# One Trainium2 kernel of four gated residual blocks: attention queries copied out of PSUM by ScalarE with their bias and selected in SBUF, and weight remainders moved to other places of VectorE's program

### What does this kernel compute?

```python
x = x + tanh(g_xattn[0]) * linear_cross(layernorm(x), ctx_1024, ...)
x = x + tanh(g_ffn[0])   * quantized_ffn(layernorm(x), ...)
x = x + tanh(g_xattn[1]) * cross_attention(ctx_1024, layernorm(x), ...)
x = x + tanh(g_ffn[1])   * L1_ffn(layernorm(x), ...)          # the change is in here

# L1_ffn: mixture of attention heads, then mixture of experts; S = 256, D = 256, HD = 128
def _moa(x, ...):                         # EA = 8 heads, the 2 best of each position are used
    gates = _topk_gates(x @ gate_w, KA)
    q = (jnp.einsum('bsd,edh->bseh', x, q_w) + q_b) * HD ** (-0.5)
    k = x @ k_w + k_b
    v = x @ v_w + v_b
    scores = jnp.einsum('bqeh,bkh->beqk', q, k)
    rel_s = jnp.einsum('bqeh,rh->beqr', q, rel_table)
    scores = scores + jnp.take_along_axis(rel_s, rel_idx[None, None], axis=-1)
    p = jax.nn.softmax(scores, axis=-1)
    ctx = jnp.einsum('beqk,bkh->bqeh', p, v)
    out = jnp.einsum('bqeh,ehd,bqe->bqd', ctx, o_w, gates)
    return out + jnp.einsum('bqe,ed->bqd', gates, o_b)

def _moe_ffn(x, ...):                     # EF = 16 experts, the 2 best of each position are used
    gates = _topk_gates(x @ gate_w, KF)
    h = jax.nn.relu(jnp.einsum('bsd,edh->bseh', x, w1) + b1)
    out = jnp.einsum('bseh,ehd,bse->bsd', h, w2, gates)
    return out + jnp.einsum('bse,ed->bsd', gates, b2)
```

### Which lines change?

Queries: ScalarE copies each head's query from PSUM into SBUF (`qsel` for head 0, a ring of three buffers `qe` for the others) and adds the head's bias, which now lies with HD along the partitions; VectorE selects from these buffers, the last head in two halves. The transposes of the one-hot choices, the bias products, their split on GpSimd, and the bias sum on VectorE are gone. Remainders: GpSimd no longer makes one for w2; VectorE makes three of w2 and one of w1 where it made three and two, the second of w1 after the softmax, and the fourth of w2 between the two halves of the output sums. The key product moves ahead of the relative products, the copy of the keys ahead of that of the relative scores, and two `warm` products ahead of the value products go.

```diff
@@ -313,7 +312,8 @@
                 sp.dma_start(lnp[:, n, :], a[name]).then_inc(ld_p, 16)
             for dst, name in ((gw, "attn_gate_w"), (kw, "k_w"), (vw, "v_w"), (gw2, "ff_gate_w")):
                 sp.dma_start(dst[:], a["L1_ffn_" + name]).then_inc(ld_p, 16)
-            for dst, name in ((qb, "q_b"), (ob, "o_b"), (b2, "ff_b2")):
+            sp.dma_start(qb[:], a["q_bT"]).then_inc(ld_p, 16)
+            for dst, name in ((ob, "o_b"), (b2, "ff_b2")):
                 sp.dma_start(dst[:], a["L1_ffn_" + name]).then_inc(ld_p, 16)
             sp.dma_start(kb[:], a["L1_ffn_k_b"].rearrange("(h a) -> h a", a=1)).then_inc(ld_p, 16)
...
@@ -445,11 +445,9 @@
             pool.wait_ge(ld_qo, 32)
             pool.wait_ge(o_own, 2)
             pool.wait_ge(o_q, KF)
-            nc.gpsimd.tensor_scalar(qwh[:], qw[:, :, SPLIT_Q * HD:], 1.0, 0.0, ALU.mult, ALU.add)
-            nc.gpsimd.tensor_scalar(qbh[:], qb[:], 1.0, 0.0, ALU.mult, ALU.add).then_inc(q_lo, 1)
+            nc.gpsimd.tensor_scalar(qwh[:], qw[:, :, SPLIT_Q * HD:], 1.0, 0.0, ALU.mult, ALU.add).then_inc(q_lo, 1)
             pool.wait_ge(q_lo, 1)
-            nc.gpsimd.tensor_tensor(qwl[:, :, SPLIT_Q * HD:], qw[:, :, SPLIT_Q * HD:], qwh[:].bitcast(F32), ALU.subtract)
-            nc.gpsimd.tensor_tensor(qbl[:], qb[:], qbh[:].bitcast(F32), ALU.subtract).then_inc(q_lo, 1)
+            nc.gpsimd.tensor_tensor(qwl[:, :, SPLIT_Q * HD:], qw[:, :, SPLIT_Q * HD:], qwh[:].bitcast(F32), ALU.subtract).then_inc(q_lo, 1)
             for t in range(TB):
                 pow_half(rs2[:, 0, t:t + 1], ve2[:, 0, t:t + 1], c_var, t + 1, tail_rstd)
             for t in range(TB):
@@ -473,8 +471,6 @@
                 pool.wait_ge(e_split, 2 * k + 1)
                 nc.gpsimd.tensor_tensor(w1l[:, k, FIRST_HALF], w1[:, k, FIRST_HALF], w1h[:, k, FIRST_HALF].bitcast(F32), ALU.subtract)\
                     .then_inc(e_split, 1)
-            pool.wait_ge(e_hi, 1)
-            nc.gpsimd.tensor_tensor(w2l[:, 0:4], w2[:, 0:4], w2h[:, 0:4].bitcast(F32), ALU.subtract).then_inc(e_split, 1)
             for t in range(TB):
                 pow_half(rs2[:, 0, t:t + 1], ve2[:, 0, t:t + 1], n_var, t + 1, tail_rstd)
 
...
@@ -893,28 +889,33 @@
             gating([ps[:, 4, EA * t:EA * t + EA] for t in range(TB)], EA, top, tidx, tif, td, te, tden, gj, hot, ghot, G, None,
                    m_log, m_d, m_e, m_gate)
 
-            for e in range(EA):
-                dve.wait_ge(m_qmm, e + 1)
-                data = query(e).unsqueeze(1).to_broadcast([P, 2, S])
-                if e == 0:
-                    ins = nc.vector.tensor_copy(qsel, data)
-                else:
-                    dve.wait_ge(m_mask, e)
-                    dve.wait_ge(m_qsel, e)
-                    ins = nc.vector.copy_predicated(qsel, mask[:, e].bitcast(U16), data)
-                ins.then_inc(m_qsel, 1)
-            dve.wait_ge(m_qsel, EA)
-            dve.wait_ge(m_qbmm, 1)
+            for e in range(1, EA - 1):
+                dve.wait_ge(m_mask, e)
+                dve.wait_ge(m_qe, e + 1)
+                if e > 1:
+                    dve.wait_ge(m_qsel, e - 1)
+                nc.vector.copy_predicated(qsel, mask[:, e].bitcast(U16), qe[:, e % 3, :].unsqueeze(1).to_broadcast([P, 2, S]))\
+                    .then_inc(m_qsel, 1)
+            dve.wait_ge(m_mask, EA - 1)
+            dve.wait_ge(m_qe, EA)
+            dve.wait_ge(m_qsel, EA - 2)
             for j in range(2):
-                nc.vector.tensor_tensor(qT[:, j, :], qsel[:, j, :], bank2(5)[:, j, :], ALU.add).then_inc(m_qT, 1)
-            for n in range(1, EF // 4):
+                nc.vector.copy_predicated(qsel[:, j], mask[:, EA - 1, j].bitcast(U16), qe[:, (EA - 1) % 3, :]).then_inc(m_qsel, 1)
+
+            def w1_low(k):
+                dve.wait_ge(e_hi, EF // 4 + k + 1)
+                nc.vector.tensor_tensor(w1l[:, k, SECOND_HALF], w1[:, k, SECOND_HALF], w1h[:, k, SECOND_HALF].bitcast(F32), ALU.subtract)\
+                    .then_inc(e_low, 1)
+
+            def w2_low(n):
                 g4 = slice(4 * n, 4 * n + 4)
                 dve.wait_ge(e_hi, n + 1)
                 nc.vector.tensor_tensor(w2l[:, g4], w2[:, g4], w2h[:, g4].bitcast(F32), ALU.subtract).then_inc(e_low, 1)
-            for k in range(KD):
-                dve.wait_ge(e_hi, EF // 4 + k + 1)
-                nc.vector.tensor_tensor(w1l[:, k, SECOND_HALF], w1[:, k, SECOND_HALF], w1h[:, k, SECOND_HALF].bitcast(F32), ALU.subtract)\
-                    .then_inc(e_low, 1)
+
+            w2_low(0)
+            w2_low(1)
+            w2_low(2)
+            w1_low(0)
             dve.wait_ge(m_kvmm, 2)
             nc.vector.tensor_tensor(val, ps[:, 0, 0:2 * HD].rearrange("p (k h) -> p k h", k=2),
                                     vb[:].unsqueeze(1).to_broadcast([P, 2, HD]), ALU.add).then_inc(m_v, 1)
@@ -939,6 +940,7 @@
                 for j in range(2):
                     nc.vector.tensor_scalar(pm[:, j, t, :], pm[:, j, t, :], mrz[:, 2 * t + j:2 * t + j + 1], None, ALU.mult)\
                         .then_inc(m_p, 1)
+            w1_low(1)
 
             for t in range(TB):
                 dve.wait_ge(m_pv, t + 1)
@@ -954,6 +956,8 @@
 
 
             for t in range(TB):
+                if t:
+                    w2_low(3)
                 dve.wait_ge(m_omm, t + 1)
                 dve.wait_ge(m_inner, t + 1)
                 then(nc.vector.tensor_tensor(inner[:, t, :], inner[:, t, :], ps[:, 4 + t, 0:D], ALU.add))
@@ -1185,19 +1189,44 @@
             nc.scalar.copy(mTh[:], mT).then_inc(q_hi, 1)
             act.wait_ge(m_d, 1)
             nc.scalar.activation(te, td, ACT.Exp).then_inc(m_e, 1)
-            for i, e in enumerate(MASK_ORDER):
+
+            def query_out(e):
+                act.wait_ge(m_qmm, e + 1)
+                if e == 0:
+                    out_, in_ = qsel, query(0).unsqueeze(1).to_broadcast([P, 2, S])
+                else:
+                    out_, in_ = qe[:, e % 3, :], query(e)
+                if e > 3:
+                    act.wait_ge(m_qsel, e - 3)
+                nc.scalar.activation(out_, in_, ACT.Identity, bias=qb[:, e:e + 1]).then_inc(m_qe, 1)
+
+            def mask_out(i):
                 act.wait_ge(m_maskmm, i + 1)
-                nc.scalar.copy(mask[:, e], bank2(6 + i % 2)).then_inc(m_mask, 1)
-                if i == 3:
-                    act.wait_ge(m_hturn, 1)
-                    nc.scalar.copy(hotT[0:EA, :], ps[0:EA, 4, :]).then_inc(m_hT, 1)
-            act.wait_ge(m_hturn, 2)
+                nc.scalar.copy(mask[:, MASK_ORDER[i]], bank2(6 + i % 2)).then_inc(m_mask, 1)
+
+            query_out(0)
+            query_out(1)
+            mask_out(0)
+            mask_out(1)
+            query_out(2)
+            mask_out(2)
+            query_out(3)
+            mask_out(3)
+            query_out(4)
+            act.wait_ge(m_hturn, 1)
             nc.scalar.copy(GT[0:EA, :], ps[0:EA, 4, 0:S]).then_inc(m_hT, 1)
+            mask_out(4)
+            query_out(5)
+            mask_out(5)
+            query_out(6)
+            mask_out(6)
+            mask_out(7)
+            query_out(7)
+            act.wait_ge(m_kvmm, 1)
+            nc.scalar.activation(kT, ps[:, 3, 0:S], ACT.Identity, bias=kb[:]).then_inc(m_k, 1)
             for t in range(TB):
                 act.wait_ge(m_rmm, t + 1)
                 nc.scalar.copy(R[:, t], ps[:, 6 + t, 0:2 * RELW].rearrange("p (j c) -> p j c", j=2)).then_inc(m_r, 1)
-            act.wait_ge(m_kvmm, 1)
-            nc.scalar.activation(kT, ps[:, 3, 0:S], ACT.Identity, bias=kb[:]).then_inc(m_k, 1)
             for k in range(KD):
                 nc.scalar.copy(w1h[:, k, SECOND_HALF], w1[:, k, SECOND_HALF]).then_inc(e_hi, 1)
             for t in range(TB):
@@ -1506,7 +1535,7 @@
 
             def m_query(e):
                 if e >= 5:
-                    pe.wait_ge(m_qsel, QUERY_BANKS.index(QUERY_BANKS[e]) + 1)
+                    pe.wait_ge(m_qe, QUERY_BANKS.index(QUERY_BANKS[e]) + 1)
                 if e == SPLIT_Q:
                     pe.wait_ge(q_lo, 3)
                 for k in range(KD):
@@ -1537,39 +1566,35 @@
                 m_masks(i)
             m_query(2)
             m_masks(2)
-            for j in range(2):
-                for t in range(TB):
-                    ins = mm(ps[0:EA, 4, j * S + t * P:j * S + t * P + P], hot[:, t, j, :], identb[:],
-                             start=True, stop=True, skip_group_check=True)
-            ins.then_inc(m_hturn, 1)
-            for e in range(3, EA):
-                m_query(e)
-                if e < EA - 1:
-                    m_masks(e)
-            pe.wait_ge(m_hT, 1)
-            pe.wait_ge(m_qsel, 5)
-            mm(bank(5), qbh[:], hotT[0:EA, :], start=True, stop=False)
-            mm(bank(5), qbl[:], hotT[0:EA, :], start=False, stop=True).then_inc(m_qbmm, 1)
-            m_masks(EA - 1)
+            m_query(3)
+            m_masks(3)
+            m_query(4)
             pe.wait_ge(m_gate, 2)
```

(39 more changed lines are left out.)

### Where does the old version spend its time?

The page is one execution under the profiler, slowest core; times in us unless marked ns, Lnnn a source line. Parts: engine busy times, 40 slices in busy tenths (PEclk is TensorE's granted clock), DMA queues, the critical chain, the costliest instruction groups (busy, mean ns, idle before and its releaser), DMA issues.

```text
span 248.5 us, 3245 instructions; the slowest of 8 cores (243.6 to 248.5 us)
## 1 busy us (share of the span) xinstructions
PE 199.1 (80%) x1108; PEld 167.6 (67%) x1108; DVE 191.0 (77%) x400; ACT 145.2 (58%) x261; POOL 109.9 (44%) x109
## 2 busy tenths in 40 slices
PE   0299397159999999999980809897699989989994
PEld 0179186158788887888860609876588777869994
DVE  0379299969998744899999879876678996695565
ACT  2066628826789656799999189694035531055551
POOL 5138447720355500998000089645279500164341
PEclk9999979657999999999997756999999999999999
DMA  4899540000000000000006993000000400000001
GB/s 75 272 366 289 196 129 20 1 0 0 3 0 0 0 3 0 1 0 0 3 0 194 360 384 161 3 0 0 1 3 0 148 3 0 0 0 3 1 0 42
DMA packets 7183, 16.52 MB, mean 66 GB/s; under 512 B 2264, under 2 KB 4864, under 8 KB 6656
## 3 DMA queue, kind: packets, MB, share of 16 engines
q1 hardware_dynamic: 6864, 16.32, 20.2%
q10 hardware_dynamic: 304, 0.01, 0.1%
HBM read 15.28 MB, written 1.05 MB: 66 GB/s over the span
## 4 chain that ended last, share of the span: by engine, by line
DVE 39%; PE 29%; DMA 9%; issue 8%; ACT 7%; POOL 5%; SPq 2%; DVEq 0%; POOLq 0%; ACTq 0%
PE ps L1237 17%; DMA gbuf<-in_L_ffn_w_gate 9%; DVE gbuf L745 6%; DVE sigbuf L739 4%; ACT ps L1161 3%; DVE w2l L913 3%; DVE amx L722 2%; DVE ubuf L776 2%; DVE sigbuf L564 2%; POOL rs L371 1%; DVE wabs L508 1%; ACT x L1167 1%; PE ps L1243 1%; POOL qwl L451 1%; PE ps L1626 1%
## 5 line engine op out<-in xcount | busy, mean ns | idle before, releaser
L1237 PE MATMUL ps<-xqh,wTh 128*128 128x512 f32 x94 | 37.6, 400 | 0.0
L1237 PE MATMUL ps<-xql,wTh 128*128 128x512 f32 x94 | 36.7, 391 | 0.0
L1237 PE MATMUL ps<-xqh,wTl 128*128 128x512 f32 x94 | 36.6, 390 | 0.0
L1250 PE MATMUL ps<-ones,ident 128*128 128x128 f32 x168 | 23.6, 297 | 6.6 <-DVE amx L776 6.5
L1250 PEld LDWEIGHTS ps<-ones,ident 128*128 128x128 f32 x168 | 22.3, 210 | 7.8 <-DVE amx L776 7.2
L437 POOL TENSOR_SCALAR ubuf<-ubuf,cup 128x1536 f32<-128x1536 f32 (+2 forms) x9 | 12.4, 1402 | 26.7 <-DVE cup L769 26.7
L664 DVE TENSOR_REDUCE amx<-gbuf 128x1 f32<-128x512 f32 x24 | 15.7, 680 | 8.4 <-ACT gbuf L1078 8.4
L431 POOL TENSOR_SCALAR gbuf<-gbuf,sg 128x2048 f32<-128x2048 f32 x5 | 13.9, 2794 | 15.1 <-DVE sg L729 15.1
L1237 PEld LDWEIGHTS ps<-xql,wTh 128*128 128x128 f32 x94 | 17.6, 188 | 3.8
L989 DVE SCALAR_TENSOR_TENSOR ubuf<-ps,ubuf 128x256 f32<-128x256 f32 x32 | 13.7, 478 | 8.2 <-PE ps L1237 8.1
L1237 PEld LDWEIGHTS ps<-xqh,wTl 128*128 128x128 f32 x94 | 17.7, 188 | 3.4
(11 more groups left out here) (319 smaller groups left out, 561.1 us busy)
## 6 DMA issues: line engine op xcount, KB each, us to landing
xwbuf<-in_L_ffn_ff_w SPq DMA_DIRECT2D x2, 2048.0 KB, 18.3
x<-in_x SPq DMA_DIRECT2D x4, 512.0 KB, 13.2
ubuf<-in_ctxT SPq DMA_DIRECT2D x2, 1024.0 KB, 17.7
xwbuf<-in_L_ffn_q_w SPq DMA_DIRECT2D x1, 1024.0 KB, 8.2
xwbuf<-in_L_ffn_o_w SPq DMA_DIRECT2D x1, 1024.0 KB, 10.9
gbuf<-in_L_ffn_w_gate SPq DMA_DIRECT2D x1, 768.0 KB, 22.5
ubuf<-in_L_ffn_w_up SPq DMA_DIRECT2D x1, 768.0 KB, 18.9
ubuf<-in_L_ffn_w_down SPq DMA_DIRECT2D x1, 768.0 KB, 25.0
```

The lines of the kernel that those rows point to most:

```text
L1237: ins = mm(out_, w[w_], v[v_], start=start and n == 0, stop=stop and n == 2, skip_group_check=True)
L1250: mm(ps[:, bank_, 0:P], ident[:], ones[:], start=True, stop=True, skip_group_check=True)
```

### How long did it take before?

| What | us |
|---|---|
| Time, median of 3 | 249.86 |
| Profiled execution's own time / its span | 250.42 / 248.5 |
| Spans of the 8 cores | 243.6 to 248.5 |
| Busy: TensorE, VectorE, ScalarE, GpSimd | 199.1, 191.0, 145.2, 109.9 |
| First mask product to last bias sum of the queries | 183.35 to 191.92 |
| VectorE's three w2, then two w1 remainders | 191.92 to 200.82 |
| First reduction over the scores (line 927) | 201.15 |
| ScalarE: copy of one mask (128x512) / of the keys with bias (128x256) | 0.58 / 0.47 |
| Wait of VectorE ahead of the first context selection (line 950), for the value products | 2.06 |

### Faster or slower?

Slower: a run takes 1.4% more time than it did.

The changed kernel takes 254.07 us where the kernel before took 249.86: the ratio is 1.0136 with a 95% interval of 1.0082 to 1.0189. Ratios, and the medians given with them, leave out executions in which one die ran visibly slower than the other or that took over 1.5% more than the fastest of the same kernel.

The account below looks back on a forecast made before the run. VectorE was taken to set the attention part's pace, then the DMA return of the skewed relative scores to be the limit; -2.3 - 0.25 + 0.5, about -2.1 us, gave 247.8 us, range 246.6 to 249.4.

Parts of the forecast that it names:

- The query side stays about as long: Attention, query selection: ScalarE's added copies make about 8.4 us in a stretch of 8.6; selected queries come 0.4 us later.
- strongest way to the other side: Query selections reading SBUF slowed twofold by GpSimd's w1 remainders, selected queries 3 us late; 250.8 us; chance of slower 0.07.
- the slower case: Selections from SBUF slowed by GpSimd undo the gain and, with the w2 overrun, give 250.8 us; chance of slower 0.07.
- Saving 2.3 us by the remainders: VectorE before the softmax: remainders need about 5.4 us in place of 8.8, queries 0.4 us later; saves 2.3 us.
- the 5.4 of the working: VectorE before the softmax: three w2 and one w1 remainders, about 1.2 us each, need about 5.4 us in place of 8.8.
- Giving back 0.5 us for the last w2 remainder: Last w2 remainder, put into a 1.52 us wait while GpSimd works, is slowed and overruns by about 0.5 us.
- Gaining 0.25 us from GpSimd's bias operations: Two bias operations on GpSimd go; 0.25 us of that counts before the score product binds.

### Why was the prediction wrong?

The prediction was 247.8 us, range 246.6 to 249.4, with 7% for slower; the kernel took 254.07 us, 1.36% over the kernel before.

**The main cause.** The change moves the query operand of VectorE's selections from PSUM to SBUF, where the mask already lies. A selection with both inputs in SBUF waits until a GpSimd subtraction (or rounding) of 128x1024 that is under way has ended. On the slowest core whole selections took up to 2.67 us in place of 0.75, a half one 2.35 in place of 0.45, and the relative products that need the selected queries started 12.2 us after the first mask product in place of 8.7 (medians of the 8 cores). With GpSimd's two w1 subtractions left out of the changed kernel it took 248.62 us, 0.77% under the kernel before (0.05 to 1.5%), and its last instruction came 5.65 us sooner than in the changed kernel; the same two left out of the kernel before moved its last instruction by 0.45 us. With GpSimd's roundings and subtractions of w1 held back until the selections were done, and no work left out, selections were at 0.74 us, the relative products started at 8.3 us, and the kernel took 252.22 us: the waiting had moved to the weight remainders, where three took 6.5 us in place of 3.5.

**"The query side stays about as long", with the selected queries 0.4 us later.** This is the step that failed: 3.5 us was measured. ScalarE was rightly seen as no limit (its copies add up to 8.5 us by the figures given and not 8.4, and it was done with the last query 7.6 us after the first mask product and 4.8 us ahead of the last selection), but VectorE's selections were costed at the duration that they had with PSUM input. The prediction used the 2.27 and 3.38 us of the w2 remainders beside GpSimd as a term for those remainders, and had the same effect on the selections, 3 us, as its strongest way to the other side. The mechanism and its size were in hand; the chance put on it was far too low. The profile of the kernel before had already shown that subtractions with both inputs in SBUF are held (1.21 us becoming 3.38) and that selections from PSUM beside the same engine are not (0.73 to 0.76 us), and the diff puts the new selections on the side that is held. Even so the slower case was priced at 250.8 us, 3.3 us under what came: it still counted the remainder gain in full, and no loss of clock.

**Saving 2.3 us by the remainders.** The remainder part alone brought the first score reduction 2.5 us forward (17.7 to 15.2 us after the first mask product) and the first expert product 1.7 us, but the last instruction 0.8 us, and the kernel took 250.18 us, a ratio of 1.0025 with the interval 0.9978 to 1.0072. So the size of this term at the scores was right, and it was mis-sized at the end. TensorE's program has 40 matmuls whose results nobody reads, 4.73 us in all, ahead of the turning of the probabilities; with the scores sooner these became the limit, and the turning began 0.9 to 1.5 us after the probabilities were ready. Then six of eight cores had a stretch of lower granted clock in the expert products, 0.64 over 4 us on one of them; the two without it gained 1.3 and 1.7 us at the last instruction, the six 0.7 to 0.8. In the changed kernel the remainders did run at 1.2 us each (four of these make 4.8 us and not the 5.4 of the working, which does not enter the sum), and VectorE then stood waiting for the skewed scores, 1.11 and 1.35 us on the slowest core, which came late because the queries were late.

**Giving back 0.5 us for the last w2 remainder.** It cost nothing that was seen: it took 1.22 us inside a wait of TensorE's output sums, of which 0.38 us was left. VectorE was first, and the one held was GpSimd: a one-column power took 1.48 us in place of 0.57, off the path.

**Gaining 0.25 us from GpSimd's bias operations.** GpSimd left that stretch of the chain of waits, and the score product took its place as forecast; from the second update of x to the first scaled score it is 2.26 us before and 2.17 after on the slowest cores, so about 0.1 us.

**What the prediction left out.** While the last selections wait, TensorE is idle for 4.35 us on the slowest core, and the mean granted clock is 0.78 over 192 to 197 us, where the slowest core before shows 1.00. It is lower again as the expert products begin, 0.72 over 220 to 226 us against 1.00; four of eight cores show that, one of eight before. The two levels are 1.2 and 2.4 GHz; the relative products went from 0.33 to 0.53 us each. The Trainium skill, page "TensorE: Matmul & The Clock Gate", section "What's actually happening", names these two levels as idle and busy; the matmuls of this trace, 0.12 us apart at one and 0.21 at the other, agree. The changed kernel's own trace points to a cost on the way: the cores with a mean of 0.76 over 188 to 202 us reached the first context selection 26.9 to 27.2 us after the first mask product, those with 0.88 after 25.9 to 26.7 us. Filling the idle stretch with 16 unread products restored the relative products to 0.33 us but did not bring the scores forward, as the store and the read of the relative scores took longer; the kernel took 252.87 us (ratio 1.0103, 1.002 to 1.0186), which is not clear of the changed kernel's 254.07. So what the clock costs in the end time stays open; that the late queries cost is shown.

### What carries over to other kernels?

Before moving an operand of a VectorE instruction from PSUM to SBUF, count its SBUF inputs and look at what GpSimd does in that stretch: a second SBUF input made VectorE wait out what was left of each GpSimd subtraction, here 3.5 us on the queries, and shifting those subtractions moved the wait to the next VectorE instructions of that kind. If one group of instructions in the profile is slow beside GpSimd (min 1.21 us, max 3.38 us at one shape), apply that to every instruction that the change makes alike, as the likeliest case and not as the rival. And where a stage is brought forward, look at what stands next in every engine's program, unread products too, and at the granted clock of the later stages: 2.5 us gained at the scores became 1.7 at the first expert product and 0.8 at the end.

### What did the runs show of the hardware that was not expected?

- The wait is for the rest of the GpSimd instruction and not a sharing of speed: in the changed kernel the half selection begun at 192.07 us, 0.44 us of work, ended 0.31 us after GpSimd's 2.66 us subtraction did. Whole selections, 0.74 us of work, ended 0.57 to 0.61 us after the GpSimd instruction, whether 0.6 or 2.2 us of it had been left.
- Not every GpSimd instruction holds: on seven of eight cores a selection begun 0.54 to 0.55 us before the end of GpSimd's 1.23 us normalisation of 128x256 took its own 0.75 us. Why was not found.
- A small instruction with one SBUF input is held too: a 128x2 scaling took 1.19 us in place of 0.17 while GpSimd subtracted.
- It works in the other direction: GpSimd's one-column power took 1.48 us in place of 0.57 beside a VectorE subtraction of 1.22 us, and its subtraction of 2.4 us took 3.35 beside VectorE's remainders in the kernel before.
- The granted clock fell in the expert products on six of eight cores when only the remainders were moved and on one of eight before, with the same TensorE program. What decides it there was not found.
